# Clearing the routed experts' double tables in pieces during the delta rule, not in the setup

### What does this kernel compute?

```python
x = x + layernorm(attention(layernorm(x)))     # gated delta rule, 16 key heads, 32 value heads of 128
x = x + layernorm(ffn(layernorm(x)))           # 64 routed experts, 6 for each token, and a shared one
...
buf = jnp.zeros((E, CAP + 1, H), x.dtype).at[se, slot].set(x[tok])[:, :CAP]
h = jax.nn.silu(jnp.einsum('ech,ehf->ecf', buf, w_gate)) * jnp.einsum('ech,ehf->ecf', buf, w_up)
out = jnp.einsum('ecf,efh->ech', h, w_down)
gathered = out[se, jnp.minimum(pos, CAP - 1)] * valid.astype(x.dtype)[:, None]
return jax.ops.segment_sum(gathered * w, tok, num_segments=Tn)
```

### What was edited?

The 32 writes of zeros leave the setup. SyncE issues two of them in the delta rule for each of the 16 pairs, one for each table, at the start of its sixth block (`rr == NB - 3`), and waits for all at the end of that stage. The tile of zeros that they read moves from the setup's own tiles to those that are kept, since it is now read longer; GpSimd still clears it at the same place in the setup.

```diff
--- before.py
+++ after.py
@@ -151,12 +151,11 @@
         beta, pre, soft, g, g_sum, g_last = (sb(n, gate_shape) for n in ("beta", "pre", "soft", "g", "g_sum", "g_last"))
         gT, eT = sb("gT", [NV, B, S]), sb("eT", [NV, B, S])
         zeros = sb("zeros", [2, NB * B * BLK])
-        zeros_wide = sb("zeros_wide", [16, ZCOLS])
 
         beta_hc, g_hc, last_hc = (sb(n, [P, 2, NK, NC]) for n in ("beta_hc", "g_hc", "last_hc"))
         beta_col, g_col, last_col, eg_col = (sb(n, [P, B, NSTEPS]) for n in ("beta_col", "g_sum_col", "last_col", "eg_col"))
         ln = LayerNorm(ctx, nc, "ln_in")
-        s = sems(ctx, nc, """x_in weights_in tables_zeroed masks_cleared masks_ready turned x_copied ba_done summed row_turned
+        s = sems(ctx, nc, """x_in weights_in masks_cleared masks_ready turned x_copied ba_done summed row_turned
             pre_ready gate_exp gate_log gate_step gates_done hc_done sums_out rows_copied rows_exp rows_out cols_in col_exp col_step
             cols_done""")
         flat = lambda ap: ap.rearrange("p c h -> p (c h)")
@@ -170,12 +169,6 @@
             for dst, src in ((w_ba[:], io["w_ba"]), (dt_row[:], io["dt_bias"].partition_broadcast(P)),
                              (a_row[:], io["A_log"].partition_broadcast(P)), (k.half_norm_w[:], io["norm_w"])):
                 sp.dma_start(dst, src).then_inc(s["weights_in"], 16)
-
-            sp.wait_ge(s["masks_cleared"], 1)
-            for t in range(NTAB // 2):
-                rows = k.tables[t].rearrange("(p q) h -> p (q h)", q=2 * TABLE // 16)
-                for part in range(ZPARTS):
-                    sp.dma_start(rows[:, part * ZCOLS:(part + 1) * ZCOLS], zeros_wide[0:16]).then_inc(s["tables_zeroed"], 16)
 
             sp.wait_ge(s["hc_done"], 3)
             for src, dst in ((g_hc, g_col), (beta_hc, beta_col), (last_hc, last_col)):
@@ -191,7 +184,6 @@
                                  src[:, b].rearrange("h (r t) -> h r t", r=NB)).then_inc(s["rows_out"], 16)
                 sp.dma_start(dst[NK].rearrange("u r b t -> u (r b t)"), zeros[:]).then_inc(s["rows_out"], 16)
             sp.wait_ge(s["rows_out"], 16 * 6)
-            sp.wait_ge(s["tables_zeroed"], 16 * NTAB // 2 * ZPARTS)
 
         @block.gpsimd
         def _(pool):
@@ -206,7 +198,7 @@
             g_.memset(k.pow_half[:], -0.5)
             for t in (k.g_col, k.tail_col, k.half_beta, k.minus_beta, k.minus_beta_eg):
                 g_.memset(t[:, NSTEPS:], 0.0)
-            g_.memset(zeros_wide[:], 0.0)
+            g_.memset(k.zeros_wide[:], 0.0)
             g_.memset(zeros[:], 0.0).then_inc(s["masks_cleared"], 1)
             pool.wait_ge(s["masks_cleared"], 1)
             g_.affine_select(out=k.ident[:], in_=k.ident[:], compare_op=ALU.not_equal, fill=1.0, base=0,
@@ -404,7 +396,7 @@
         gated = sb("gated", [P, 2, B, C])
         credits = sb("credits", [P, 6])
 
-        s = sems(ctx, nc, """w_in w_z_in conv_w_in w_out_in g_in e_in started
+        s = sems(ctx, nc, """tables_zeroed w_in w_z_in conv_w_in w_out_in g_in e_in started
             projected_kq projected_v projected_z ssq_summed grammed turned u_turned squared inverted
             ks_done vt_done core_done grown core_turned y_projected
             raw_in tap_in conv_tanhed z_tanhed decayed vb_out u_out ul_out vt_out squares_out core_out
@@ -434,6 +426,12 @@
             def load_w_z(pair):
                 src = io["w_proj"][bass.ds(pair, 1)].rearrange("o p k t c -> (o p) k t c")
                 sp.dma_start(w_z[:], src[:, :, Z_:]).then_inc(s["w_z_in"], 16)
+
+            def clear_tables(pair):
+
+                for t in range(NTAB // 2):
+                    rows = k.tables[t].rearrange("(p q) h -> p (q h)", q=2 * TABLE // 16)
+                    sp.dma_start(rows[:, bass.ds(pair * ZCOLS, ZCOLS)], k.zeros_wide[0:16]).then_inc(s["tables_zeroed"], 16)
 
             def load_w_out(pair):
                 sp.dma_start(w_out[:], io["w_out"][bass.ds(pair, 1)].rearrange("o p u h -> (o p) u h")).then_inc(s["w_out_in"], 16)
@@ -461,6 +459,8 @@
 
             def body(pair, rr, n):
                 ahead = lambda by: (pair, rr + by) if rr_is_low(rr, by) else (pair + 1, rr + by - NB)
+                if isinstance(rr, int) and rr == NB - 3:
+                    clear_tables(pair)
                 if isinstance(rr, int) and rr == NB - 2:
 
                     sp.wait_ge(s["projected_v"], n + 2)
@@ -486,6 +486,7 @@
                 for rr in range(NB - 3, NB):
                     body(pair, rr, pair * NB + rr)
 
+            sp.wait_ge(s["tables_zeroed"], 16 * NTAB // 2 * pairs)
             for name in ("w_in", "w_z_in", "conv_w_in", "w_out_in"):
                 sp.wait_ge(s[name], 16 * (pairs + 1))
             sp.wait_ge(s["g_in"], 32 * (pairs * NB + 3))
@@ -1154,6 +1155,7 @@
         self.mask_l = sb("mask_l", [P, C])
         self.mask_u = sb("mask_u", [P, C])
         self.half_norm_w = sb("half_norm_w", [P, 1])
+        self.zeros_wide = sb("zeros_wide", [16, ZCOLS])
 
         self.g_col = sb("g_col", [P, NSTEPS + 4, B])
         self.tail_col = sb("tail_col", [P, NSTEPS + 4, B])
```

### What did one profiled run look like?

The page is one execution under the profiler, slowest core; times in us unless marked ns, Lnnn a source line. Parts: engine busy times, 40 slices in busy tenths (PEclk is TensorE's granted clock), DMA queues, the critical chain, the costliest instruction groups (busy, mean ns, idle before and its releaser), DMA issues. The chain is left out here.

```text
span 3357.7 us, 150552 instructions
## 1 busy us (share of the span) xinstructions
PE 3066.2 (91%) x57280; PEld 2420.7 (72%) x57280; DVE 2361.8 (70%) x5828; ACT 1953.0 (58%) x5384; POOL 1797.2 (54%) x3922
## 2 busy tenths in 40 slices
PE   3499999999999999999999999999999999965791
PEld 2477777777777777777777777777777777743470
DVE  2377777777777777777777777777777777776424
ACT  2266666666666666666666666666666666652001
POOL 1255556555555556555565555655556555550363
PEclk9699999999999999999999999999999999987655
DMA  9201110011000010001010101000101010111486
GB/s 120 55 15 29 22 28 21 25 22 25 25 25 20 24 26 19 29 16 31 19 31 16 30 19 28 22 25 20 25 25 25 21 25 25 19 27 32 117 200 133
DMA packets 113591, 122.49 MB, mean 36 GB/s; under 512 B 16436, under 2 KB 105492, under 8 KB 113044
## 3 DMA queue, kind: packets, MB, share of 16 engines
q1 hardware_dynamic: 107928, 113.84, 15.3%
q0 software_dynamic: 5632, 8.26, 1.4%
HBM read 103.65 MB, written 17.60 MB: 36 GB/s over the span
## 5 line engine op out<-in xcount | busy, mean ns | idle before, releaser
L868 DVE SCALAR_TENSOR_TENSOR conv<-raw,conv_w,conv 128x256 f32<-128x256 f32 x1560 | 773.7, 503 | 448.2 <-ACT conv L746 411.1
L1101 POOL TENSOR_TENSOR core_ms<-core_ss,q_scale 128x2 f32<-128x2 f32 x256 | 72.7, 284 | 1032.9 <-ACT squares L799 1032.9
L503 PE MATMUL bank<-xT,w_proj 128*128 (+1 forms) x2080 | 563.7, 394 | 45.0 <-DMA w_proj<-in_w_proj 45.0
L786 ACT COPY rounds<-pair_bank 128x768 f32<-128x768 f32 x516 | 409.1, 793 | 247.1 <-PE pair_bank L582 247.1
L920 DVE TENSOR_TENSOR plus_one<-rounds,ident_half 128x256 f32<-128x256 f32 x774 | 410.8, 531 | 198.9 <-ACT rounds L786 188.7
L582 PE MATMUL pair_bank<-rounds 64*64 64x64 f32 x18576 | 457.1, 225 | 3.0 <-ACT rounds L786 3.0
L582 PEld LDWEIGHTS pair_bank<-rounds 64*64 64x64 f32 x18576 | 370.8, 134 | 111.1 <-issue 111.1
L503 PEld LDWEIGHTS bank<-xT,w_proj 128*128 128x128 f32 x2080 | 356.2, 191 | 104.1 <-issue 67.4
L773 ACT ACTIVATE vb<-bank,v_scale 128x128 f32<-128x128 f32 x516 | 161.6, 369 | 439.9 <-PE bank L534 439.9
L582 PE MATMUL pair_bank<-rounds,plus_one 64*64 64x64 f32 x10320 | 282.5, 221 | 22.8 <-DVE plus_one L920 5.3
L653 PE MATMUL bank<-w_out,gated 128*128 128x256 f32 x1024 | 285.8, 401 | 9.1
(11 more groups left out here) (277 smaller groups left out, 6488.3 us busy)
## 6 DMA issues: line engine op xcount, KB each, us to landing
e_blk<-e_rows SPq DMA_DIRECT2D x260, 128.0 KB, 4.0
g_blk<-g_rows SPq DMA_DIRECT2D x262, 64.0 KB, 3.4
w_gate_up<-in_w_gate_up SPq DMA_DIRECT2D x64, 192.0 KB, 3.5
w_proj<-in_w_proj SPq DMA_DIRECT2D x17, 512.0 KB, 4.0
table<-zeros_wide SPq DMA_DIRECT2D x32, 264.0 KB, 9.6
part<-table SPq DMA_DIRECT2D x32, 256.0 KB, 10.5
w_down<-in_w_down SPq DMA_DIRECT2D x32, 192.0 KB, 4.3
w_z<-in_w_proj SPq DMA_DIRECT2D x17, 256.0 KB, 3.0
```

Of the source, the lines that this page charges most:

```text
L503: mm = te.matmul(bank[bk][:, place * 2 * BLK:(place + 1) * 2 * BLK], w, k.xT[:, kt, bass.ds(rr * 2, 2)].rearrange("p c b i -> p b c i"), s ...
L786: a.copy(rounds[:, i % 2].rearrange("p b s w x -> p b (s w x)"), pair_bank[:, :, 0:6 * C]).then_inc(s["ul_out"], 1)
L868: v.scalar_tensor_tensor(out=conv[:, t], in0=raw[:, t, :, w:w + BLK], scalar=conv_w[:, t, w:w + 1], in1=conv[:, t], op0=ALU.mult, op1=ALU. ...
```

### How long did it take before?

| | |
|---|---|
| median of 3 runs | 3366.95 us (3360.93 to 3368.62) |
| profiled execution, its own time | 3359.45 us |
| its span | 3357.7 us |
| PE busy | 3066.2 us, 91% of the span |
| DVE / ACT / POOL busy | 70% / 58% / 54% |
| writes of zeros to the tables | 32 of 264 KB, 9.6 us from issue to landing (median) |
| mean granted TensorE clock | 0.944 of full speed |

### What did the forecast say?

The prediction took SyncE's in-order queue of zeros to end the setup last. Column copies 24.2 us earlier plus 4.2 us of backlog gave 28.4 us, with about nothing back: 3366.95 less 28.4 is 3339 us, range 3330 to 3350.

### Did it help?

Faster: a run takes 0.88% less time than it did.

The changed kernel takes 3332.9 us (median of 5 runs, 3328.98 to 3341.37), beside 3360.93 us for the kernel before in the same comparison. By the medians that is 28.0 us less. The ratio of the runs is put at 0.9912, with a 95% interval of 0.9897 to 0.9927, which is 24.5 to 34.6 us less. Its profiled execution took 3337.9 us with a span of 3336.2 us, against 3357.7 us before.

A forecast was written before the change was run, and what follows sets the result against it.

The forecast's parts named there:

- the setup would end 28.4 us earlier: Setup, SyncE's queue: without the zeros, column copies start 24.2 us earlier and their first four lose 4.2 us of backlog.
- The backlog term: Setup: first four column copies took 6.67 us, next four 2.52; the 4.2 us difference goes with the queued zeros.
- Nothing new holds the setup: Setup's second half: rows written to DRAM wait for `eT`, ready at 68.7 us, before the columns' issue ends at about 70.
- Nothing comes back in the delta rule: Delta rule: two writes per pair, 5 us of issue, fit SyncE's 14.2 us wait for `qg`; at most some tenths per pair.
- The writes' landing: Delta rule: the two writes land in 9.6 us, the backlog's figure, ending within SyncE's wait for GpSimd.
- The way to the other side: Delta rule: `e_blk` and `g_blk` loads queue behind zeros, 80 us less the 28, about 3419 us; slower by over 0.2%: 0.02.
- TensorE's clock after a shorter idle stretch: TensorE, idle 44.97 us before the delta rule: its clock after a shorter idle may give or take a microsecond.

### Why was the prediction right?

**The cause.** The prediction said that the setup would end 28.4 us earlier and that nothing would come back. The change gains by taking 32 writes of zeros out from in front of the column copies in SyncE's in-order queue. In the setup the queue was busy with them until 86.7 us, while the copies' last source was ready at 62.4 us. Without them the copies were issued at 62.70 instead of 86.73 us and the delta rule's first product came at 80.53 instead of 109.21 us, 28.7 us earlier. The measured gain is 28.0 us in the first comparison (3360.93 to 3332.9 us) and 31.1 us in a second one (3365.55 to 3334.43 us). With 16 of the writes put back, whose issue ended at 44.3 us, the first product came at 80.75 us and the time stayed 27.9 us under the kernel before; with 24 put back, ending at 65.6 us, it came at 87.98 us. What the zeros cost was the part of the queue past the moment when the sources were ready, with some 4 us that the first copies behind a backlog took longer, and nothing of the rest.

**The backlog term.** The prediction read 4.2 us out of one difference: the first four column copies took 6.67 us to issue and the next four 2.52, and it put the rest down to the zeros queued ahead. After the change they took 2.44 us. With 24 writes before them they took 6.58 us again, with 16 that had long been issued 2.46. The term is right. The copies also landed later behind zeros: a median of 3.2 us after their issue (at most 6.7) in the kernel before and 3.5 us (at most 7.0) with 24 writes ahead, against 2.0 us after the change. The Trainium skill, page "DMA: Bandwidth & Descriptors", section "Queues, rings and completion order", says that each DMA engine takes the descriptors of a queue in ring order; by that rule small copies wait behind large writes of the same queue, and these landings agree.

**Nothing new holds the setup.** The prediction checked whether the rows of `eT` would hold SyncE once the zeros were gone, and found 68.7 us against a need at 70. In the trace after, `eT` was done at 67.2 us and the rows were issued at 70.36 us, as forecast.

**Nothing comes back in the delta rule.** The prediction put the writes into SyncE's mean wait of 14.2 us for GpSimd. From the first product to the last load of `w_out` the stage took 2880.1 us after and 2880.3 us before. The writes' landing was set at 9.6 us, from the setup's backlog; with two at a time it was 5.3 us. With four more writes for each pair, 64 in all, the time was still 28.7 us under the kernel before and the stage took 2882.0 us, where traces without them have 2878.4 to 2881.4, so there was room for three times the zeros.

**The way to the other side was real, and avoided by the pieces alone.** The prediction named loads that queue behind the zeros as the risk. With all 32 writes issued in one go early in the delta rule the setup gained the same 28.6 us, but the next load of `e_blk` was issued only at 185.69 us, GpSimd waited 34.6 us for it, and the kernel took 3381.8 us, 15.6 more than the 3366.2 us of the kernel before. The stage lost 42.3 us: 34.6 in that wait, 5.5 in the block before it while the zeros were being written, from a cause that is not shown, and the other 2.2 shortly before and behind the two. Leaving the setup was one half of the change; pieces small enough for a gap in the same queue were the other half.

**What the prediction left out: the spread between executions.** It allowed a microsecond for TensorE's clock after a shorter idle stretch, and the delta rule's length, 2880.3 us before and 2880.1 after, bears that out. It had no term for what the clock does in one execution and not in the next. Between executions of one and the same kernel the 64 products of the setup's gates take 7.4 or 13.9 us (276 or 422 ns each), and the same form in the routing stage varies the same way: its stage took 95.8 us in one trace of the kernel before and 104.7 us in another. That made the first two spans differ by 21.5 us, where the first products differ by 28.7, and whoever had only these two would have looked for a cost of the change in the routing stage. Two traces with the long routing stage, 104.7 and 104.6 us, have spans 28.5 us apart. In the setup the variation means something new after the change. Before, an early finish of the gates was lost in SyncE's queue: with products of 7.4 us the first product still came at 109.17 us. Behind a free queue it is gained: 73.48 instead of 80.53 us in the one trace that had it, of the kernel with six writes for each pair, whose setup is the changed kernel's. In the routing stage the granted clock shows it: 0.82 of full speed on average where the products took 7.4 us and 0.61 where they took 13.9. In the setup the same cause is only argued, from the same two lengths: there the profile gives a granted clock of 1.00 for either. The Trainium skill, page "TensorE: Matmul & The Clock Gate", section "What's actually happening", says that the point of a kernel at which the clock rises differs between runs. That fits, but no row of the setup shows it.

**The number.** The forecast of 3339 us was 3366.95 less 28.4. The gain was right within a microsecond in the first comparison (28.0 us) and within three in the second (31.1 us). The 6 us between 3339 and 3332.9 are the kernel before, whose median was 3366.95 us in three runs and 3360.93 in five: with such a spread of the base, a total can miss by as much with every step right.

### What carries over to other kernels?

Compare, in a queue that issues in order, the moment when it becomes free with the moment when the next transfer's source is ready: in this kernel only the excess cost time, and removing half of the work won all of it. Work that nobody needs soon belongs in a gap of that queue that is longer than the work, in pieces of that size; the same work in one go can cost more than it did in its old place. Before reading a difference of a few microseconds between two traces as an effect, look at stages that the change does not touch, and take a second trace of the kernel before.

### What did the runs show of the hardware?

- A write of 264 KB from 16 partitions took 2.5 us of the queue once several were under way (32 in 79.58 us), but two issued into an idle queue took 0.84 us to issue together, and four right behind two such 9.84 us. The cost at the issuing engine appeared only behind earlier writes that were still under way.
- The same 64 products took 276 or 422 ns each from one execution to the next, with no change in the code. In the setup the granted clock read 1.00 for both, so that column did not show what their lengths did.
- Four copies of 64 KB issued behind such writes took 6.58 to 6.67 us to issue, and 2.44 to 2.46 us where none were under way.
- With 32 writes in one go the delta rule took 42.3 us longer, of which 34.6 us were the wait for one load; the block before that wait took 5.5 us longer than in the changed kernel.
